# Written-out opening and closing orders, a new steady order, whole 512-byte rows for v, and one semaphore per load, in a fused attention and feed-forward kernel

## The edit

- **Lists.** `START` (some 400 steps) and `END` (some 270) replace the periods before the steady loop and after it. `LOOP_FROM, LOOP_TO = 4, 14` stay ten periods of a new `ORDER`. Each engine still does its own steps in the order of the list.
- **Weight pieces are steps.** `load` n (SP), `hi` n (ScalarE), `lo` n (VectorE), and the small preparations (`emb_scale`, `scale_cols`, `own`, `mblk`, `masks`, ...) stand in `START` with names of their own. The piece b is split by one ScalarE and one VectorE instruction in place of four on VectorE.
- **Loads.** Each small load, or pair of them, has a semaphore of its own (`loaded[...]`) in place of a count on `emb_loaded` and `v2_loaded`. `w_emb` and the condition are issued from ScalarE's queue. `cT` now lies in `xm`, `mblk` in `vs2`.
- **v.** `vs2` and `vj` put both tiles of a group of heads side by side, so a DMA of `b_move` moves 32 rows of 512 bytes. The 16 other columns go to a tile `ha`; `b_v_out` becomes two ScalarE instructions.

The core of the diff, with a line or two of the tables:

```diff
-    ("x_load", 2), ("m_mul", -1), ("a_pv0", 0), ("m_turn", -1), ("x_scale", 1), ("a_pv1", 0), ("m_out", -1),
...
+    ("x_load", 2), ("x_norm1", 1), ("f_half2", -2), ("b_v_out1", -1), ("a_turn1", 0), ("b_shift1", -1),
...
+LOOP_FROM, LOOP_TO = 4, 14
+START = [
+    ("ld_emb", 0), ("first_rms", 0), ("b_emb_one", 0), ("emb_scale", 0), ("scale_cols", 0), ("emb_shift", 0),
...
+END = [
+    ("f_hi1", 12), ("f_lo1", 12), ("b_v_out1", 13), ("a_k_out3", 14), ("a_k_out1", 14), ("a_k_out2", 14),
...
-        vs2 = sb("vs2", [P, TB, D + R])
-        vj = sb("vj", [P, TB, 4, 4 * R])
+        vs2 = sb("vs2", [P, 4, TB, 4 * R])
+        ha = sb("ha", [P, TB, R])
+        vj = sb("vj", [P, 4, TB, 4 * R])
...
+        def run(eng, do, looped=True):
+            for name, n in START:
+                do(name, n, n % 2)
             if looped:
                 with eng.Fori(LOOP_FROM, LOOP_TO - 1, 2) as p:
-                    period(do, p, 0)
-                    period(do, p + 1, 1)
+                    for odd in range(2):
+                        for name, shift in ORDER:
+                            do(name, p + (odd + shift), (odd + shift) % 2)
...
+            for name, n in END:
+                do(name, n, n % 2)
...
-                            sp.dma_start(vj[32 * j:32 * j + 32, :, b, :],
-                                         vs2[32 * b:32 * b + 32, :, 4 * R * u:4 * R * u + 4 * R]).then_inc(v_moved, 16)
+                            sp.dma_start(vj[32 * j:32 * j + 32, b].rearrange("p t r -> p (t r)"),
+                                         vs2[32 * b:32 * b + 32, u].rearrange("p t r -> p (t r)")).then_inc(v_moved, 16)
...
+                if name == "ld_emb":
+                    act.dma_start(we[:, :, :], w_emb.rearrange("(k p) n -> p k n", p=P)).then_inc(loaded["we"], 16)
+                    act.dma_start(cT[:, :, :], condT.rearrange("(k p) n -> p k n", p=P)).then_inc(loaded["we"], 16)
...
-                    act.activation(vs2[:, t, :], Xb[:, 0:D + R], ACT.Copy).then_inc(done[name], 1)
+                    act.activation(vs2[:, :, t, :], Xb[:, 0:D].rearrange("p (u r) -> p u r", u=4), ACT.Copy)
+                    act.activation(ha[:, t, :], Xb[:, D:D + R], ACT.Copy).then_inc(done[name], 1)
```

More of the change, by code:

```diff
@@ L59 @@
-LOOP_FROM = 2 * ((3 - min(s for _, s in ORDER)) // 2)
-LOOP_TO = LOOP_FROM + 2 * ((NB + FIRST - LOOP_FROM) // 2)
-SHIFT = dict(ORDER)
-X_BANK_READER = {"x_turn": "x_scale", "a_v": "a_v_out", "r_turn": "r_lo", "b_v0": "b_v_out0", "b_v1": "b_v_out1"}
-X_BANK_ORDER = [name for name, _ in ORDER if name in X_BANK_READER]
[9 rows of a table added]
+    ("a_flip0", 0), ("m_mul", -1), ("a_pv0", 0), ("a_pv1", 0), ("x_scale", 1), ("m_turn", -1), ("x_shift", 1),
+    ("o_odd", 0), ("m_out", -1), ("o_even", 0), ("f_down3", -2), ("o_hi", 0), ("f_gate0", -1), ("x_hi", 1),
[7 rows of a table added]
+]
@@ L67 @@
+X_BANK_READERS = {"x_turn": ["x_scale"], "a_v": ["a_v_out"], "r_turn": ["r_lo"],
+                  "b_v0": ["b_v_out0"], "b_v1": ["b_v_out1"]}
 PIECES = [("qkv0", 768), ("qkv1", 768), ("w_out", 512), ("q2", 512), ("k2", 512), ("a2", 32),
@@ L160, in bass_adaln_attention_ffn @@
         Db = ctx.enter_context(nc.psum_tensor("down_bank", [P, 512], F32))
-        done = {name: sem(name) for name, _ in ORDER if name[:2] != "f_" and name[2:] not in ("load", "move")}
+        done = {name: sem(name) for name, _ in ORDER if name[:2] != "f_" and name[2:] != "load" and name != "b_move"}
         f_up, f_gate, f_tanh, f_half, f_mul, f_hi, f_lo, f_down, f_out = (
@@ L196, in wait_dma @@
                 eng.wait_ge(s, 8 * n + (8 if odd else 16))
+        steady = [(name, p + shift) for p in range(LOOP_FROM, LOOP_TO) for name, shift in ORDER]
+        x_bank_uses = [(name, n) for name, n in START + steady + END if name in X_BANK_READERS]
         def wait_x_bank(pe, name, n):
-            p = n - SHIFT[name]
-            i = X_BANK_ORDER.index(name)
-            for back in range(1, 2 * len(X_BANK_ORDER)):
-                turns, j = divmod(i - back, len(X_BANK_ORDER))
-                before = X_BANK_ORDER[j]
-                m = p + turns + SHIFT[before]
-                if not isinstance(n, int) or 0 <= m < NB:
-                    wait(pe, done[X_BANK_READER[before]], m)
-                    return
@@ L210, in period @@
-        def period(do, p, odd, weights=None):
-            for name, shift in ORDER:
-                if weights and isinstance(p, int):
-                    for at, step, piece in WEIGHTS_AT:
-                        if (at, step) == (p, name):
-                            weights(piece)
-                n = p + shift
-                if not isinstance(n, int) or 0 <= n < NB:
-                    do(name, n, (odd + shift) % 2)
-        def run(eng, do, weights=None, looped=True):
-            for p in range(FIRST, LOOP_FROM):
-                period(do, p, p % 2, weights)
+            i = x_bank_uses.index((name, n))
```

380 lines of the change are left out of this document (213 added, 167 removed), and 115 rows, old and new, of tables (END, ORDER, START).

## The program it belongs to

```python
scale, shift = split(cond @ W_emb + b_emb)              # one row per sequence
xn = rms(x) * g_norm * (1 + scale) + shift
q, k, v = split(xn @ W_qkv)                             # 16 heads of 16, q and k normalized per head
o = softmax(q k^T / 4) v
r = o + o @ W_out                                       # the residual stream
attn = causal_attention(rms(r) * ln1, Wq, Wk, Wv, Wo)
mod = 0.1 * tanh(attn @ A)
h = rms(r) * ln2
gate = silu(h @ W_in.T + (mod * (h @ A)) @ B)
out = x + r + (gate * (h @ W_up.T)) @ W_down.T
```

## Baseline

| | us |
|---|---|
| median of 3 runs (675.0 to 676.04) | 675.9 |
| the profiled execution, its own time | 674.3 |
| its span, from first to last instruction | 672.5 |
| TensorE matmul busy in the span | 599.9 (89%) |
| VectorE, ScalarE, GpSimd busy | 461.7, 368.7, 218.4 |
| mean granted TensorE clock | 0.954 |

### One profiled run, no edit

How to read it: one execution, slowest core, us unless ns; L and a number is a source line. 1 busy time by engine, 2 the same in 40 slices (tenths; PEclk the granted TensorE clock), 3 DMA queues, 4 the chain that set the end, 5 groups by cost and what they waited for, 6 DMA issues and landing times.

```text
span 672.5 us, 22378 instructions
## 1 busy us (share of the span) xinstructions
PE 599.9 (89%) x9056; PEld 553.0 (82%) x9056; DVE 461.7 (69%) x1074; ACT 368.7 (55%) x770; POOL 218.4 (32%) x196
## 2 busy tenths in 40 slices
PE   2345569999999999999999999999999999997987
...
PEclk9755979999999999999999999999999999998989
...
GB/s 155 48 153 68 21 40 2 35 32 34 34 18 50 12 55 9 27 34 32 33 33 33 18 49 14 53 9 27 35 31 32 34 32 19 34 15 35 8 26 17
DMA packets 40151, 24.32 MB, mean 36 GB/s; under 512 B 24016, under 2 KB 38992, under 8 KB 40064
## 3 DMA queue, kind: packets, MB, share of 16 engines
q1 hardware_dynamic: 40064, 23.02, 12.4%
...
## 4 chain that ended last, share of the span: by engine, by line
PE 66%; SPq 14%; DVE 7%; ACT 4%; DMA 4%; issue 3%; POOL 1%; POOLq 0%; ACTq 0%; DVEq 0%
SPq L338 14%; PE gate_bank L387 11%; PE up_bank L387 9%; PE b_banks L387 7%; PE down_bank L581 7%; PE a_banks L379 7%; PE x_bank L379 5%; PE b_banks L379 4%; PE a_banks L472 4%; PE b_banks L399 2%; DMA vj<-vs 2%; PE gate_bank L567 2%; PE b_banks L534 2%; PE a_banks L399 2%; PE x_bank L490 1%
## 5 line engine op out<-in xcount | busy, mean ns | idle before, releaser
L979 POOL TENSOR_TENSOR qk<-qk,rx 128x512 f32<-128x512 f32 x32 | 34.3, 1092 | 229.4 <-DVE rx L783 229.4
L991 POOL TENSOR_TENSOR gl<-gu,gh 128x512 fp32r<-128x512 f32 x64 | 81.6, 1285 | 70.5 <-ACT gh L735 70.5
L387 PE MATMUL up_bank<-uh,wup_hi 128*128 128x256 f32 x256 | 78.7, 307 | 0.7 <-DVE gu L885 0.7
L387 PE MATMUL gate_bank<-uh,win_hi 128*128 128x256 f32 x256 | 75.0, 293 | 0.3
L387 PE MATMUL up_bank<-ul,wup_hi 128*128 128x256 f32 x256 | 72.9, 285 | 0.0
L387 PE MATMUL up_bank<-uh,wup_lo 128*128 128x256 f32 x256 | 72.7, 284 | 0.0
L581 PE MATMUL down_bank<-wdn_hi,gh 128*128 128x256 f32 x256 | 71.9, 281 | 0.7 <-POOL gl L991 0.7
L581 PE MATMUL down_bank<-wdn_hi,gl 128*128 128x256 f32 x256 | 72.1, 282 | 0.0
L581 PE MATMUL down_bank<-wdn_lo,gh 128*128 128x256 f32 x256 | 72.0, 281 | 0.0
L387 PE MATMUL gate_bank<-ul,win_hi 128*128 128x256 f32 x256 | 71.7, 280 | 0.0
L387 PE MATMUL gate_bank<-uh,win_lo 128*128 128x256 f32 x256 | 71.6, 280 | 0.0
(11 more groups left out here) (153 smaller groups left out, 1811.7 us busy)
## 6 DMA issues: line engine op xcount, KB each, us to landing
xa<-in_x SPq DMA_DIRECT2D x16, 256.0 KB, 2.8
xres<-in_x SPq DMA_DIRECT2D x16, 256.0 KB, 2.9
vj<-vs SPq DMA_DIRECT2D x256, 16.0 KB, 1.8
out<-outb SPq DMA_DIRECT2D x16, 256.0 KB, 3.2
...
```

The source lines that it names most:

```text
L387: mm = pe.matmul(dst, w[a][:, k, c0:c0 + P], mov[b][:, k, :], start=(first and k == 0 and j == 0), stop=(last and k == KT - 1 and j == 2), ...
L979: pool.tensor_tensor(heads_of, heads_of, rx[:, 32 * t:32 * t + 32].unsqueeze(2).to_broadcast([P, 2 * H, HD]), ALU.mult).then_inc(done[name ...
L991: pool.tensor_tensor(gl[:, c % 2], gu[:, c % 2], gh[:, c % 2].bitcast(F32), ALU.subtract).then_inc(f_lo, 1)
```

## Timing with the edit

The kernel now needs 3.7% less time.

The changed kernel takes 650.25 us (median of 4 runs, 646.94 to 653.58) where the kernel before, beside it on the same chip, takes 675.45 (4 runs, 674.49 to 676.04). The ratio is 0.9628, with a 95% interval of 0.9572 to 0.9685: 25 us less. The forecast was 648.5. The profiled run of the changed kernel is its longest (653.58 us, span 651.8); the span of the shortest was 645.1.

A forecast was written before the change was run, and what follows sets the result against it. The loop was taken as bound by TensorE's work, the opening as 100 us of chain through blocks 0 and 1, then full TensorE. Opening -14.3, loop -4, end -9 sum to -27.3: forecast 648.5 us, range 635 to 668.

The forecast's parts named there:

- First `a_qk`, block 0: Opening: earlier input and loads bring the first `a_qk` from 21.35 to 15.4 us, 6 us earlier.
- `a_pv` of block 0: Opening: block 0's `a_pv` comes at about 41.5 to 43 us instead of 52.98, 10 to 11.5 earlier.
- Block 1: Opening: chains of blocks 0 and 1 run side by side; block 1's `a_pv` 21 us earlier, `r_mm` at 81, not 100.27.
- The rival with full clock: Opening: shorter idle stretches also bring full clock; -22 there, -5 loop, -11 end, 638 us in all; chance 13%.
- -14.3: Opening as a whole: 175.2 us in place of 189.5; bounds -22 and -4.
- the term behind it: Opening after block 1's `r_mm`: 2 us for `f_gate0` and `m_turn` moved behind it, 3 us for new short stalls.
- The loop: Ten steady periods: the wait of `b_pv` for the values' move goes, -4 us; bounds -6 and +8.
- What a DMA of 32 whole rows costs to issue: Values' move in the loop: taken as 0.5 us per issue, against 0.6 to 0.7 before.
- The end: Closing part after the loop: two thirds of 13.6 us of waits and lost clock go, -9 us; bounds -4 and -12.
- The 512-byte rows change nothing: Rival: issue price stays at 0.7, loop gives 0 to +4, ends lose a little, 656 us; chance 8%.
- Slower: Rival: in the loop `a_k_out` queues behind `b_exp` on ScalarE, copies come late; 684 us if 3.5 us late; chance 8%.
- The opening stays a chain: Rival: ScalarE's in-order queue holds block 1 until 93; -5 opening, -4, -6, 661 us; chance 17%.

The follow-up runs named there:

- a_start_old: Changed kernel with the steps of `START` back in the order of the kernel before; ScalarE's load queue, load semaphores, loop and end kept: 654.36 us, ratio to before 0.9707.
- a_again: The changed kernel run again with no edit: 650.46 us, ratio to the kernel before 0.9637.
- a_start_old_loads: a_start_old with w_emb and condT back on SyncE and the first matmuls waiting for all ten loads: 658.65 us, ratio to before 0.9746.
- a_warm: Changed kernel with extra identity matmuls into an unused bank in ten TensorE waits of the opening: 643.13 us, ratio to before 0.9533.
- a_move_late: Changed kernel where SyncE holds each of the loop's moves until the next block's first transposes are done: 658.82 us, ratio to before 0.9797.
- b_new_rows: Kernel before with only the 512-byte rows of the values' tiles, order and loads as before: 671.59 us, ratio to before 0.9960.
- b_warm: Kernel before with extra identity matmuls into its free down bank ahead of ten waiting steps of its opening: 665.81 us, ratio to before 0.9858.
- a_old_rows: Changed kernel with the values' tiles back in 256-byte runs, lists kept: 650.72 us, ratio to before 0.9659.
- a_warm_more: a_warm with 16 for 8 extra matmuls ahead of block 0's `b_pv`, 3 for 5 ahead of block 1's first `a_qk`, 2 ahead of its `r_mm`: 646.97 us.

## Review

### Why the prediction was right in its sum and wrong in its steps

*First `a_qk`, block 0.* Forecast 15.4, measured 16.66. The input's norm and transpose took as long as estimated (`x_turn` at 11.24, `x_scale` at 12.00), but from `x_scale` to `a_qk` are 4.66 us and not 3.9. That "the lo pieces now run beside `x_shift`, `x_hi` and `x_lo`" was counted as free, and it was not. Here is `x_shift` on GpSimd, first after, then in a_start_old, where the lo pieces stand ahead of `x_scale` as before:

```profile
12.85 1.75 POOL L1095 TENSOR_TENSOR xm<-xm,shiftT 128x512 f32<-128x512 f32 x1 [12.41 <-DVE xm L1003]
```

```profile
13.67 1.05 POOL L1106 TENSOR_TENSOR xm<-xm,shiftT 128x512 f32<-128x512 f32 x1 [13.23 <-DVE xm L1014]
```

The two lo pieces beside it took 2.67 us on VectorE, 1.83 before; in a_again they took 1.81 and `x_shift` 2.62. So side by side one of the two or both took longer; why, no run tests. The new list brought nothing at this milestone: a_start_old has its first `a_qk` at 16.77, a_start_old_loads at 20.84, so 4.1 of the 4.7 us from 21.35 are the loads'. About 3 of them reach the loop's start (a_start_old_loads).

*`a_pv` of block 0* came at 41.80, as forecast (41.5 to 43), but partly by luck: the first `a_qk` was 1.3 us late, the products at half clock, and at held clock it comes at 38.71.

*Block 1, the step that failed.* "Adding these up from 42 I get block 1's `a_scores` at about 62 and `a_pv` at about 74" has no term for the clock, and its milestones are those of full clock. The earlier trace rows showed 0.56 in just that place, and the forecast used it only for a rival in which the clock would improve. So the full clock was counted in the main term, and then once more as a gain on top. In the changed kernel the clock of this stretch is as low as before: 0.71 up to `r_mm` of block 1, 0.74 before (columns as in the earlier trace rows):

```profile
0.00:100.27 100.27, 47.51 (x702) 39.96 (x703) 58.95 (x133) 43.18 (x86) 18.50 (x20) 0.74 0.28 81
```

a_warm shows that this makes the difference: with the clock at 0.98 the milestones and the loop's start are within 2.5 us of the forecast (block 0 is 3 us ahead of it). Of the 9.3 us by which the opening missed in the first profile, 8.7 (184.54 to 175.88) come back when the clock is held; from the fastest of the five profiles with this list (179.87), 4.0 of 4.7.

*The rival with full clock* named the right cause with the wrong sign: shorter idle stretches did not raise the clock by themselves. The Trainium skill, "TensorE: Matmul & The Clock Gate", section "Why this matters for your kernels", asks that TensorE not be left idle for long between bursts of matmuls; the trace agrees that filling its waits brings the clock from 0.71 to 0.98. What exactly lets the clock fall is not shown here: in a_warm it fell in the middle of block 0's `a_pv`, 1 us after a wait of 1.73 us, and not at block 1's `a_pv` (71.55).

*What the opening's list is worth.* With -14.3 less 6 for the loads and the lo pieces, the forecast gave it some 8 us. a_start_old says 3.9, at held clock 1.8 to 3.0. At held clock the milestone came out (`r_mm` of block 1 at 79.84, 10 us earlier than in the old list); the term behind it, "2 us" of work moved behind and "3 us for new short stalls", was too small: in place of these 5 us, 7.2 were measured at held clock.

*The loop* gained 6.5 for 4, by another cause. "What a DMA of 32 whole rows costs to issue" was taken as 0.5 us; it is 0.591, and before it was 0.597 (the 0.6 to 0.7 of the forecast is a mean that takes in one or two long issues of each sixteen). The forecast's own sentence for that price, a wait of 0.3 to 1.8 us in each period, failed too, for two reasons: the 1.8 us of landing count from the start of the last issue (counted from its end, 267.66, it would be 269.46, and `b_pv` started at 269.16 without a wait), so 0.6 us was counted twice; and the move starts with the transposes, not 0.4 us behind them. With both, it lands just in time, and a_move_late shows what one more microsecond costs. Yet this wait is not where most of the 6.5 us lie. TensorE's idle time in the loop fell by 0.9 us only (6.2 to 5.3; 3.3 less for `vj`, but 1.1 more within `a_pv`, and more in gaps too short to be listed). The other 5.6 are busy time, which fell from 361.4 to 355.8 us for the same work. That goes with the order: the three profiles with the old loop (before, b_new_rows, b_warm) have 360.6 to 361.4 us, the nine with the new one unedited 355.3 to 357.8. Part of it is that the first products of a step are shorter. Two groups of the loop (count, then busy us and mean ns, then idle us), before:

```profile
L387 PE MATMUL gate_bank<-uh,win_hi 128*128 128x256 f32 x160 | 46.5, 291 | 0.0
...
L379 PE MATMUL b_banks<-wres_hi,oh 128*128 128x256 f32 x40 | 12.3, 306 | 0.1
```

and after:

```profile
L493 PE MATMUL gate_bank<-uh,win_hi 128*128 128x256 f32 x160 | 44.7, 279 | 0.0
...
L485 PE MATMUL b_banks<-wres_hi,oh 128*128 128x256 f32 x40 | 11.2, 280 | 0.0
```

These two give 2.9 us. The forecast held that no more than the idle 6.2 us could be had; part of the waiting may have been booked as busy. That is argued, not tested; why the new order has less is open.

*The end* was right, -9.2 for -9, and the wait of the earlier trace rows is nearly gone (0.5 us for `vj` are left). The steady order has a share of 3.8 in it that was not foreseen.

*The other rivals.* "The 512-byte rows change nothing" (8%) was right as far as the runs tell, but its price was not: the loop gained without them. "Slower" did not occur: TensorE waits for no `k1p` in the loop. "The opening stays a chain" gave the opening the -5 of the first profile, for another reason.

So the span of the profiled run was missed by 6.6 us (9.3 in the opening, less 2.5 in the loop and 0.2 at the end). That the medians are only 1.75 us apart is partly luck: this run lies 3.3 us above the median of its kernel, and 1.6 us had been added for the median.

### What to carry to other kernels

Add up a chain at the clock that the rows of that place show, and give the full clock a price of its own. Where TensorE waits in a latency-bound stretch, matmuls on constants into a free bank can pay: here they gave 7 to 10 us in every order, more than the hand-made order of the opening (2 to 4). Work moved beside other work is not free until a row shows it. What is gained at a milestone counts only after one asks what work was moved behind it.

### What had not been expected

- One DMA from SBUF to SBUF of 16 KB costs SyncE 0.59 us to issue whether it copies 64 runs of 256 bytes or 32 of 512, though the page counts 24016 packets under 512 B before and 7632 after. The Trainium skill, "DMA: Bandwidth & Descriptors", section "Specifications", names 512 B as the least transfer for line rate; here the issue became 1% shorter by it and the landing stayed at 1.8 us (a_old_rows, a_again), and the sixteen issues take most of a move.
- In every move of the loop one or two issues of the sixteen take some 0.9 to 1.9 us instead of 0.59 (the largest value of the rows above: 1.546, 1.731, 1.882). Why is open.
- a_warm and a_warm_more have the same mean clock in their profiles (0.992) and differ by 3.8 us in their medians. One group of twelve products was at full clock in the first and at half clock in the second, where it took 2.3 us longer.
- `x_shift` on GpSimd took 1.75 to 2.62 us beside the lo pieces on VectorE, and 1.05 where they stood ahead of it.
